# Six local attention layers: rounds written out, and values weighed for two heads in one product

**Profile.** The page is one execution under the profiler, slowest core; times in us unless marked ns, Lnnn a source line. Parts: engine busy times, 40 slices in busy tenths (PEclk is TensorE's granted clock), DMA queues, the critical chain, the costliest instruction groups (busy, mean ns, idle before and its releaser), DMA issues. The chain is left out here.

```text
span 6581.1 us, 176810 instructions
## 1 busy us (share of the span) xinstructions
PE 5641.2 (86%) x68448; PEld 3000.9 (46%) x68448; DVE 4274.9 (65%) x6118; ACT 3981.7 (61%) x7279; POOL 3115.9 (47%) x2540
## 2 busy tenths in 40 slices
PE   6898899979995776679999998999888888988997
PEld 2333333333331222245555555555555555555554
DVE  3888211166656889866666666666666666666665
ACT  4333344436664655457767777777677677766776
POOL 2555000030003444456666666666566666666664
PEclk8999899989997887889999999999999999999998
DMA  0000000020000000032222222222222222222222
GB/s 23 1 0 0 26 0 0 0 51 15 18 2 3 1 0 0 24 98 58 59 67 70 58 57 79 58 60 60 73 57 60 63 73 55 60 67 67 57 60 59
DMA packets 180689, 269.82 MB, mean 41 GB/s; under 512 B 40960, under 2 KB 67279, under 8 KB 178895
## 3 DMA queue, kind: packets, MB, share of 16 engines
q1 hardware_dynamic: 179790, 257.63, 15.0%
HBM read 42.99 MB, written 12.78 MB: 8 GB/s over the span
## 5 line engine op out<-in xcount | busy, mean ns | idle before, releaser
L2290 DVE TENSOR_TENSOR d_rotated<-d_p_bank,d_rotary 128x1024 f32<-128x1024 f32 x768 | 940.4, 1224 | 955.8 <-ACT d_squares L2121 952.4
L1861 POOL TENSOR_TENSOR d_units<-d_rotated,d_inverse_norms 128x512 f32<-128x512 f32 x768 | 966.0, 1282 | 1052.7 <-ACT d_inverse_norms L2139 1052.7
L1909 PE MATMUL d_p_bank<-d_w_qkv,d_x 128*128 128x512 f32 x2304 | 1208.6, 614 | 100.6 <-issue 49.2
L1854 POOL TENSOR_TENSOR d_rotated<-d_rotated 128x512 f32<-128x512 f32 x768 | 967.9, 1274 | 348.2 <-DVE d_rotated L2290 347.7
L2121 ACT ACTIVATE d_squares<-d_p_bank 128x512 f32<-128x512 f32 x768 | 829.7, 1080 | 466.8 <-PE d_p_bank L1909 463.0
L1921 PE MATMUL d_t_bank<-ident,d_units 128*128 128x128 f32 x3072 | 442.4, 286 | 117.8 <-ACT d_q_turned L2148 109.0
L557 POOL TENSOR_TENSOR c_state_times_c<-c_state,c_c_rows 128x512 f32<-128x512 f32 x256 | 347.2, 1378 | 408.7 <-DVE c_state L658 336.3
L1921 PEld LDWEIGHTS d_t_bank<-ident,d_units 128*128 128x128 f32 x3072 | 357.0, 145 | 398.6 <-ACT d_q_turned L2148 242.4
L1964 PE MATMUL d_t_bank<-d_probs_turned,d_v_windows 64*64 64x32 f32 x24576 | 438.0, 221 | 98.5 <-issue 98.3
L1964 PEld LDWEIGHTS d_t_bank<-d_probs_turned,d_v_windows 64*64 64x64 f32 x24576 | 400.0, 136 | 260.0 <-issue 259.7
L1909 PEld LDWEIGHTS d_p_bank<-d_w_qkv,d_x 128*128 128x128 f32 x2304 | 374.8, 192 | 310.3 <-issue 199.3
(11 more groups left out here) (344 smaller groups left out, 10368.2 us busy)
## 6 DMA issues: line engine op xcount, KB each, us to landing
d_v_windows<-d_v SPq DMA_DIRECT2D x1152, 128.0 KB, 2.4
d_v_windows<-d_v SPq DMA_DIRECT2D x768, 64.0 KB, 2.0
d_w_qkv<-in_d_wqkv SPq DMA_DIRECT2D x36, 256.0 KB, 5.6
q_q_all<-q_parts_dram SPq DMA_DIRECT2D x128, 64.0 KB
rotary_of_layers<-d_rotated SPq DMA_DIRECT2D x5, 1024.0 KB, 3.9
d_rotary<-rotary_of_layers SPq DMA_DIRECT2D x10, 512.0 KB, 5.7
q_parts_dram<-q_q_parts SPq DMA_DIRECT2D x8, 384.0 KB, 10.1
d_w_o<-in_d_wo SPq DMA_DIRECT2D x6, 512.0 KB, 7.1
```

The source lines that it names most:

```text
L1854: pool.tensor_tensor(rot[:, n, 0, :], rot[:, n, 0, :], rot[:, n, 1, :], ALU.add).then_inc(rope_sum, 1)
L1861: pool.tensor_tensor(unit_qk[:, n, :, :].rearrange("p h d -> p d h"), rot[:, n, 0, :].rearrange("p (d h) -> p d h", h=8), inv_n[:, 8 * n:8 ...
L1909: pe.matmul(p_b[n % 2][:, :], lhsT=xs[i % 2][:, :], rhs=w_qkv[:, n * LANES:n * LANES + LANES], start=True, stop=True).then_inc(proj, 1)
L2290: dve.tensor_tensor(out, x, turn, ALU.mult).then_inc(rope_ready, 1)
```

**Timings so far.**

| | before |
|---|---|
| median of 3 runs | 6579.34 us (6564.58 to 6581.73) |
| profiled execution, its time / its span | 6583.13 us / 6581.1 us |
| TensorE, matrix products | 5641.2 us busy, 86%, 68448 instructions |
| TensorE, weight loads | 3000.9 us busy, 46%, 68448 |
| VectorE | 4274.9 us busy, 65%, 6118 |
| ScalarE | 3981.7 us busy, 61%, 7279 |
| GpSimd | 3115.9 us busy, 47%, 2540 |

**Reference program.**

```python
def local_attention(q, k, v):           # each window sees itself and the one before: 64 keys
    ...
    bk2, bv2 = (look(bk), look(bv))
    sim = jnp.einsum('bhwie,bhwje->bhwij', bq, bk2) * QK_SCALE
    sim = jnp.where(mask, -jnp.finfo(sim.dtype).max, sim)
    attn = jax.nn.softmax(sim, -1)
    out = jnp.einsum('bhwij,bhwje->bhwie', attn, bv2)
    return out.reshape(b, h, n, d)
...
for i in range(DEPTH):
    x = attn_layer(shift_tokens(x), Wqkv[i], q_scale[i], k_scale[i], Wo[i]) + x
    x = ffn_layer(shift_tokens(x), ln_g[i], ln_b[i], W1[i], b1[i], W2[i], b2[i]) + x
```

**Modification.** The four loops over rounds and the one of the DMA queue are written out, 24 rounds in a row. The buffer of turned probabilities doubles: head 2e has its own columns with zeros on partitions 64 to 127, and head 2e+1 with zeros on 0 to 63. `attend` then multiplies all 128 rows of the values of a pair by 64 columns (32 of each head) in one product, 32 products instead of 64 in a step. `keep_probs` copies each bank in two instructions of 64 partitions. The results lie by windows (two windows in a bank), and ScalarE can keep the first two windows before the other two are done. On TensorE, `attend` moves from between projections 3 and 4 to between 4 and 5, and `project_out` from before projection 5 to after it.

```diff
-        pt = sb("probs_turned", [P, PAIRS, P])
+        pt = sb("probs_turned", [P, PAIRS, 2, P])
...
+        attended_first = sem("d_attended_first_half_ready")
...
                 for i in range(2):
                     dve.memset(v[i][:, :, :], 0.0)
+                    dve.memset(pt[i * LD:i * LD + LD, :, 1 - i, :], 0.0)
...
-                with sp.Fori(L * BATCH + 1, L * BATCH + BATCH - 1) as T:
+                for T in range(L * BATCH + 1, L * BATCH + BATCH - 1):
...
-            with pool.Fori(0, ROUNDS - 1) as T:
+            for T in range(0, ROUNDS - 1):
...
                 for w in range(4):
                     q = slice(w * WINDOW, (w + 1) * WINDOW)
+                    to = t_b[w // 2][:, :].rearrange("p (j r c) -> p j r c", j=4, r=2)
+                    at = slice(w % 2 * WINDOW, w % 2 * WINDOW + WINDOW)
                     for j in range(4):
                         for g in range(2):
-                            for r in range(2):
-                                rows, e = slice(r * LD, r * LD + LD), 2 * j + g
-                                ins = pe.matmul(t_b[r][g * LD:g * LD + LD, j * P + w * WINDOW:j * P + (w + 1) * WINDOW],
-                                                lhsT=v_win[par][rows, w, e, :], rhs=pt[rows, e, q], start=True, stop=True,
-                                                skip_group_check=True)
+                            ins = pe.matmul(to[g * LD:g * LD + LD, j, :, at], lhsT=v_win[par][:, w, 2 * j + g, :],
+                                            rhs=pt[:, 2 * j + g, :, q], start=True, stop=True, skip_group_check=True)
+                    if w == 1:
+                        ins.then_inc(attended_first, 1)
                 ins.then_inc(attended, 1)
...
                 score(T, i)
-                if has_c:
-                    before_attend(Tc * (TILES // 2 * 160) + (i_c // 2 * 160 + 160), i_c % 2, job + 6)
                 if has_a:
                     project(Tn, i_n, 3)
-                if has_c:
-                    attend(i_c % 2)
-                if piece == 0:
-                    ff_var(F, g)
-                elif piece == 1:
+                if piece == 1:
...
                 if has_a:
                     project(Tn, i_n, 4)
                 if has_c:
-                    project_out(Tc, i_c, t * 2 + 1, job + 8)
+                    before_attend(Tc * (TILES // 2 * 160) + (i_c // 2 * 160 + 160), i_c % 2, job + 6)
+                    attend(i_c % 2)
+                if piece == 0:
+                    ff_var(F, g)
                 if has_a:
                     project(Tn, i_n, 5)
+                if has_c:
+                    project_out(Tc, i_c, t * 2 + 1, job + 8)
...
-            with pe.Fori(1, ROUNDS - 1) as T:
+            for T in range(1, ROUNDS - 1):
...
             def keep_probs(t, h):
                 act.wait_ge(p_turned, t * 2 + h + 1)
                 at_least(act, attended, t)
-                act.activation(pt[:, 4 * h:4 * h + 4, :].rearrange("p e c -> p (e c)"), t_b[h][:, :], ACT.Copy).then_inc(kept, 1)
-
-            def keep_attended(t, r):
-                act.wait_ge(attended, t + 1)
+                for r in range(2):
+                    rows = slice(r * LD, r * LD + LD)
+                    ins = act.activation(pt[rows, 4 * h:4 * h + 4, r, :], t_b[h][rows, :].rearrange("p (e c) -> p e c", e=4), ACT.Copy)
+                ins.then_inc(kept, 1)
+
+            def keep_attended(t, half):
+
+                act.wait_ge(attended if half else attended_first, t + 1)
                 at_least(act, o_mm, t)
-                act.activation(att_t[:, 4 * r:4 * r + 4, :].rearrange("p j c -> p (j c)"), t_b[r][:, :], ACT.Copy).then_inc(kept, 1)
+                act.activation(att_t[:, :, half * LD:half * LD + LD].rearrange("p (r j) c -> p j r c", r=2),
+                               t_b[half][:, :].rearrange("p (j r c) -> p j r c", j=4, r=2), ACT.Copy).then_inc(kept, 1)
...
-            with act.Fori(1, ROUNDS - 1) as T:
+            for T in range(1, ROUNDS - 1):
...
-            with dve.Fori(1, ROUNDS - 1) as T:
+            for T in range(1, ROUNDS - 1):
```

**Predicted.** TensorE, busy nine tenths of each slice, was taken to set the local layers' pace. The prediction wrote 6579 - 115 - 60 + 40 = 6464 us, less 20 us for the later place: 6445 us, range 6350 to 6550 us.

**Effect.** Faster: a run takes 2.2% less time than it did.

| | before | after |
|---|---|---|
| median of 4 runs | 6579.6 us (6564.58 to 6581.73) | 6431.92 us (6428.51 to 6437.16) |
| ratio | | 0.9781, interval 0.9764 to 0.9798 |
| profiled execution, time / span | 6583.13 / 6581.1 us | 6437.16 / 6435.4 us |

A forecast was written before the change was run, and what follows sets the result against it.

The forecast's parts named there:

- the later place: Attention products later on TensorE in each local-layer step: takes waits off TensorE, another 20 us off.
- The turns cost 4 to 7 us each: Local layers, 21 passes from one loop round to the next, one entry and one exit: about 115 us go.
- Half the instructions end the 0.8 us pauses: Products with the values, 192 local-layer steps: fewer instructions to bring in saves 0.3 us each, about 60 us.
- The two copies more cost 40 us: ScalarE's probability copies, two becoming four of the same length: 0.2 us charged a step, about 40 us lost.
- The way that it named for this cost: Longer copies delay ScalarE's next square by about 0.8 us; VectorE's rotation and so projection 4 wait for it.
- The term of the turns: Writing out the local-layer loops removes 21 turns, one entry and one exit, 4 to 7 us each: about 115 us.
- the terms for the attention products: Local-layer steps: 60 us saved by half the instructions, 40 us lost to copies, 20 us saved by the later place.

**Why the prediction was right.**

It said 6445 us, 6350 to 6550, and faster; 6431.92 us was measured, a ratio of 0.9781 to before (0.9764 to 0.9798).

Its sum has a slip. It wrote 6579 - 115 - 60 + 40 = 6464 us; these terms give 6444 us, and with the 20 us that it took off for the later place 6424 us. So 6445 us is not what its terms say; they said 6424 us, 8 us under the measured time where the forecast was 13 us over it.

**The main cause is the turn of the loops, 116 us of 148 us, and of this some 97 us are TensorE's loop.** With the five loops over rounds written out and nothing else changed the kernel took 6461.61 us beside 6577.58 us. With all of them written out but TensorE's, it took 6570.99 us beside 6589.75 us: only 19 us of the gain stay. At each of 21 turns TensorE stood some 2.3 us (49.2 us for 21) after its jump, and a second time a few instructions later, for over 1 us at 14 of them; at 8 of the turns its granted clock was then 0.57 to 0.59 over 8 us, which made the step 2.2 us longer than at the 8 turns where it stayed at 1.00. The step that held the turn took 22.47 us in the mean and takes 16.70 us now.

- *The turns cost 4 to 7 us each, about 115 us in all.* Right: 5.5 us a turn and 116 us, measured alone. It was read by setting four steps over a turn, 81.3 us, against the same four pieces of work, 75.1 us, that were said to lie in the last round, which is written out. The first of those four, up to the mark at 6368.52 us, is still the loop's last step, so the stretch crosses the loop's exit. The reading holds all the same: the step over the exit took 17.4 us, against 16.96 us in the mean with the loops written out, so the exit cost next to nothing. The Trainium skill, Advanced Engine Details and Errata, section Control Flow Timing, gives a compare-and-branch about 108 ns. By that alone 21 turns would be 2.3 us, an estimate; no run here shows a turn that cheap, and the measurement decides. The same page, section ISA Cache, states that instructions are kept in lines of 256. The trace agrees: its code transfers are of 16 KB, 590 of them for 9.67 MB. With only the first instruction of TensorE's loop set to the start of such a block, the second pause went at all 21 turns, and pauses elsewhere grew (115.7 us in the products with the values where there had been 92.1 us). That the pauses are TensorE's wait for its own instructions follows from this and from the transfers: all 21 second pauses, and all 138 in the products with the values, end 1.2 to 1.7 us behind the end of one of them, though such transfers lie 6.7 us apart in the mean. The first pauses end 1.6 to 2.4 us behind one, and two transfers start close together at each turn and nowhere else.
- *The clock.* The prediction's 6 us a turn took it in without naming it, since it was read from whole steps; at 8 turns of 21 the lower clock cost 2.2 us each, some 18 of the 116 us. The Trainium skill, TensorE: Matmul & The Clock Gate, section "HAM oscillation — how this bites in real kernels", says that gaps in the stream of products send the clock back to its lower level; the trace agrees with it at the turn where a pause of 2.41 us stands before a clock of 0.61, and at 7 others, while at 8 turns with pauses as long the clock stayed at 1.00.
- *Half the instructions end the 0.8 us pauses in the products with the values, 60 us, while the busy time stays.* Right in mechanism. The 64 instructions of 64 columns take 2.09 us in a step where 128 of 32 columns took 2.07 us, and the pauses fell from 92.1 us to 0.3 us. With the joint products put in alone, all loops written out, the kernel took 6414.34 us, 47 us less than the 6461.61 us; that is after the cost of the copies. So of 85 us of pauses gone (95.9 to 10.7 us) 47 us were left.
- *The two copies more cost 40 us.* Their 1.2 us a step on ScalarE are real (2.41 us for four, 1.14 us for two), but their share was not measured by itself. Joint products with copies netted 47 us where the prediction had 60 - 40 = 20 us, so together these two terms were too cautious by 27 us. The way that it named for this cost, from the square over VectorE's rotation to projection 4, is real, but shows only together with the later place (next point).
- *The later place of the attention products takes another 20 us off.* **This is the step that failed.** Added to the joint products, the later place made the kernel slower, from 6414.34 to 6431.92 us. It is a cure for the same pauses, not a further gain: alone, with the old 64 products, it brought 6461.61 us down to 6418.29 us and the pauses from 95.9 to 11.2 us, as the joint products did (to 10.7 us). The two bursts of small products, scores and values, had one projection between them, and either fewer instructions or a second projection between them leaves time to bring in code. Once the pauses are gone, the move has little left to take. The prediction held that it gives ScalarE time for its copies before projection 4. It did the opposite: it took away the 2.1 us of products that stood between projections 3 and 4, and TensorE then waited 75.4 us for VectorE's rotation before projections 4 and 5, against 2.4 us with the same four copies in the old place and nothing with two copies in the later one. Some other waits shrank, so that 17.6 us were left of it; that this wait is what makes the difference is read from the traces and was not tested by itself.

The two errors of 27 and 38 us had opposite signs, so the terms for the attention products summed to -40 us in the prediction and to -30 us in the runs, and the slip of 20 us moved the forecast to the other side of the measured time. The term of the turns was right for its reason. That the total came within 13 us is partly luck.

**What to carry to other kernels.**

Before pricing a loop of a kernel whose body is thousands of instructions of TensorE, measure a step that holds the turn against the same step where the code is written out; here a turn cost 5.5 us. When two edits take away the same wait, price them one after the other, not side by side: each of two was worth 43 to 47 us alone, both together 30 us. Small products in dense bursts can run out of instructions; here either half the instructions or a second projection between two bursts took away nine tenths of these pauses (95.9 us to 10.7 and 11.2 us).

**What the runs showed of the hardware that was not expected.**

- The cost of a turn depends on what lies around it: 22.5 us for the step with the code of before, 20.75 us with the same code and its head at the start of a block of 256 instructions, 19.05 us with the shorter code of the joint products, 16.7 to 17.0 us with no turn.
- The trace shows transfers of code of 16 KB each, and TensorE went on 1.2 to 1.7 us behind the end of one at all 138 pauses in the products with the values and at all 21 second pauses of the turns. Straight code has such pauses too: with all loops written out there were 146 of them in the same products, 95.9 us.
- Moving a loop's code in memory changed the time of steps far from its head: seven steps took 134.13 us in place of 131.94 us (131.4 us with the code unmoved on the same chip), with the same instructions.
- A copy by ScalarE of 64 partitions x 512 took as long as one of 128 x 512: 591 ns in the mean, where a copy of 128 x 512 took 597 ns. Splitting a copy by partitions doubled its cost.
- At the turn the profile put the second idle time down to a copy of ScalarE. It went away when only the place of the code was changed, so a named releaser can be one that had merely ended before.
